# Expert stage of a two-layer block: pairs of token tiles, the inner layer made transposed

**Profiler page.** How to read it: one execution, slowest core, us unless ns; L and a number is a source line. 1 busy time by engine, 2 the same in 40 slices (tenths; PEclk the granted TensorE clock), 3 DMA queues, 4 the chain that set the end, 5 groups by cost and what they waited for, 6 DMA issues and landing times. The chain is left out here.

```text
span 3870.3 us, 60915 instructions
## 1 busy us (share of the span) xinstructions
PE 3350.1 (87%) x17120; PEld 1831.0 (47%) x17121; DVE 2496.0 (64%) x6032; ACT 1541.9 (40%) x2093; POOL 1302.2 (34%) x1668
## 2 busy tenths in 40 slices
PE   4999997887885999999699799999999653899998
PEld 3666665664552444444355323333333242566665
DVE  2555564885665878787255588888888376344444
ACT  0333322333442555555343246666666421111111
POOL 1354443224553333333365500000000144244444
PEclk7999998998996999999899889999999876999999
DMA  2000000002337333332255732222222375222221
GB/s 86 19 17 17 20 15 11 10 11 78 110 109 142 104 110 104 104 107 80 73 200 190 193 79 84 88 82 81 83 85 63 121 279 207 79 65 65 64 65 46
DMA packets 252796, 343.32 MB, mean 89 GB/s; under 512 B 36258, under 2 KB 214546, under 8 KB 252562
## 3 DMA queue, kind: packets, MB, share of 16 engines
q1 hardware_dynamic: 239826, 302.06, 25.8%
q0 software_dynamic: 9024, 36.86, 2.5%
q10 hardware_dynamic: 3840, 3.15, 0.7%
HBM read 211.66 MB, written 129.74 MB: 88 GB/s over the span
## 5 line engine op out<-in xcount | busy, mean ns | idle before, releaser
L1641 DVE TENSOR_REDUCE full_mx<-full_psS 128x1 f32<-128x512 f32 x1024 | 649.4, 686 | 63.2 <-PE full_psS L1499 60.8
L1597 ACT ACTIVATE full_pT<-full_psT 128x1024 f32<-128x1024 f32 x512 | 496.2, 1021 | 219.4 <-PE full_psT L1521 216.4
L1201 ACT ACTIVATE causal_pT<-causal_psT 128x1024 f32<-128x1024 f32 (+3 forms) x512 | 334.3, 705 | 233.1 <-PE causal_psT L1129 232.5
L1499 PE MATMUL full_psS<-full_ks,full_qs 96*128 96x512 bf16 x1024 | 361.9, 398 | 19.9 <-DMA full_ks<-parts_dram 19.7
L1309 POOL TENSOR_SCALAR_AFFINE_SELECT causal_pT<-causal_pT 128x256 f32<-128x256 f32 x512 | 205.0, 406 | 408.8 <-ACT causal_pT L1201 404.7
L1252 DVE TENSOR_REDUCE causal_mx<-causal_psS 128x1 f32<-128x384 f32 (+1 forms) x512 | 306.1, 620 | 37.4 <-PE causal_psS L1111 34.0
L1107 PE MATMUL causal_psS<-causal_ks,causal_qs 96*128 96x128 bf16 (+3 forms) x1024 | 282.0, 314 | 39.5 <-DMA causal_ks<-parts_dram 20.3
L1521 PE MATMUL full_psT<-full_qs,full_ks 98*128 98x512 bf16 x1024 | 304.2, 382 | 8.0 <-issue 4.2
L1538 PE MATMUL full_psO<-full_pT,full_vp 128*32 128x512 f32 x2048 | 273.6, 606 | 0.2
L1687 POOL TENSOR_TENSOR full_vp<-full_vd,full_one 128x1024 f32<-128x1024 f32 x16 | 30.3, 1892 | 722.2 <-DMA full_vd<-v_dram 722.2
L1499 PEld LDWEIGHTS full_psS<-full_ks,full_qs 96*128 96x128 bf16 x1024 | 94.5, 97 | 337.6 <-DVE full_mx L1641 236.1
(11 more groups left out here) (262 smaller groups left out, 5874.5 us busy)
## 6 DMA issues: line engine op xcount, KB each, us to landing
exp_rt<-rows_dram SPq DMA_DIRECT2D x68, 386.0 KB, 3.0
parts_dram<-rot_parts SPq DMA_DIRECT2D x16, 1536.0 KB, 6.0
causal_qs<-parts_dram SPq DMA_DIRECT2D x384, 64.0 KB, 2.2
parts_dram<-mid_parts SPq DMA_DIRECT2D x16, 1536.0 KB, 5.9
full_qs<-parts_dram SPq DMA_DIRECT2D x384, 64.0 KB, 2.2
causal_ks<-parts_dram SPq DMA_DIRECT2D x360, 64.0 KB, 2.2
full_ks<-parts_dram SPq DMA_DIRECT2D x360, 64.0 KB, 2.2
x_res<-in_x SPq DMA_DIRECT2D x16, 512.0 KB, 4.1
```

The costliest lines, as they stand in the source:

```text
L1201: nc.scalar.activation(pT[:, u % 2, 2 * pr:2 * pr + 2, first_q(kt):T], psT[:, pr, :, first_q(kt):T], ACT.Exp, scale=HD ** -0.5).then_inc(e ...
L1499: last = nc.tensor.matmul(out, qs[p][0:KS, h, qt * P:(qt + 1) * P], ks[p][0:KS, h, 0:seen(qt)], start=True, stop=not causal)
L1597: nc.scalar.activation(pT[:, u % 2, 2 * pr:2 * pr + 2, first_q(kt):T], psT[:, pr, :, first_q(kt):T], ACT.Exp, scale=HD ** -0.5).then_inc(e ...
L1641: nc.vector.reduce_max(mx[:, qt, h:h + 1], psS[:, bank(b - 1, False, ("S", n)), 0:seen(qt)], axis=AX.X).then_inc(max_done, 1)
```

**Starting point.**

| what | before |
|---|---|
| median of 3 runs | 3867.23 us (3862.62 to 3868.51) |
| profiled execution: time, span | 3872.0 us, 3870.3 us |
| TensorE busy, whole span | 3350.1 us (87%) |
| TensorE busy, 3500 to 3600 us | 100.00 us of 100, granted clock 1.00 |
| VectorE, ScalarE, GpSimd busy, 3500 to 3600 us | 45.65, 17.13, 43.15 us |
| transfers, 3500 to 3600 us | 64 GB/s |
| transfers, 3180 to 3220 us (routing) | 236 GB/s |
| ScalarE, one copy of 128x256 out of PSUM | 0.384 us |
| ScalarE, one Relu of 128x1024 out of PSUM | 1.024 us |
| VectorE, one pass of the LayerNorm, 128x256 | 0.485 us |
| GpSimd, one pass of 128x256; issue of one scatter | 0.728 us; 1.058 us |
| TensorE, weight load for one output matmul (in its shadow); the output matmuls, by their number | 0.190 us; 230.6 us for 1008 |

**Task.**

```python
x = _layer_norm(src + attn, ln1_g, ln1_b)
keys = (x @ router_w + router_b)[..., 0]
expert_idx = jnp.remainder(jnp.floor(keys).astype(jnp.int32), N_EXPERTS)
ff_out = jnp.zeros_like(x)
for e in range(N_EXPERTS):
    h = jax.nn.relu(x @ W1[e] + b1[e])
    y = h @ W2[e] + b2[e]
    ff_out = ff_out + jnp.where((expert_idx == e)[..., None], y, 0.0)
return _layer_norm(x + ff_out, ln2_g, ln2_b)
...
x = x + gb * _L1_ffn_ref(h, ...)
```

**Change tried.** The expert stage works on 35 pairs of tiles (256 rows), 32 for the tokens and 3 for incomplete ones. The inner layer is made transposed: a block of 128 columns of W1 is the stationary side, the transposed x of the pair the moving side, so inner units stand on the partitions, the bias is one number for each partition and goes into ScalarE's Relu, and the transposes of the inner layer and VectorE's bias addition are gone. W1 is loaded for each pair (1 MB) instead of once for each expert. Padding rows are written by 5 plain transfers of 256 rows from the SyncE queue. The LayerNorm, gate and residual work on pairs, one pair's rsqrt, normalization and scatter after the other.

```diff
-ROW_X1, ROW_X, ROW_GATE, ROW_ID, ROW = 0, C, 2 * C, 3 * C, 3 * C + 4
+ROW_X1, ROW_ID, ROW_X, ROW_GATE, ROW = 0, C, C + 4, 2 * C + 4, 3 * C + 4
+PAIR = 2 * P
...
-                for w, n in ((k.moe_w1, "moe_W1"), (k.moe_w2, "moe_W2")):
-                    sp.dma_start(w[:, bass.ds(i, 1)].rearrange("p o k f -> p (o k) f"),
-                                 d[n][bass.ds(i, 1)].rearrange("o (k p) f -> p (o k) f", p=P)).then_inc(k.moe_loaded, 16)
+                sp.dma_start(k.moe_w2[:, bass.ds(i, 1)].rearrange("p o k f -> p (o k) f"),
+                             d["moe_W2"][bass.ds(i, 1)].rearrange("o (k p) f -> p (o k) f", p=P)).then_inc(k.moe_loaded, 16)
...
-        PADS = 2 * NE
-        w1, w2 = k.moe_w1, k.moe_w2
-        b1 = sb("b1", [P, NE, FF])
+        PADS = NE + 1
+        w2 = k.moe_w2
+        w1 = [sb(f"w1_{i}", [P, CB, FF]) for i in range(RING)]
+        b1 = sb("b1", [P, NE, FB])
...
-        rt = [sb(f"rt{i}", [P, ROW]) for i in range(RING)]
-        x1T = [sb(f"x1T{i}", [P, CB, P]) for i in range(2)]
-        hid = sb("hid", [P, FF])
-        hidT = sb("hidT", [P, FB, P])
-        t = [sb(f"t{i}", [P, C]) for i in range(RING)]
-        stats, mv = sb("stats", [P, 6]), sb("mv", [P, 2, 2])
+        rt = [sb(f"rt{i}", [P, 2, ROW]) for i in range(RING)]
+        x1T = sb("x1T", [P, CB, PAIR])
+        hidT = sb("hidT", [P, FB, PAIR])
+        t = [sb(f"t{i}", [P, 2, C]) for i in range(RING)]
+        stats, mv = sb("stats", [P, 2, 6]), sb("mv", [P, 2, 2, 2])
         pool_pause = sb("pool_pause", [P, 1])
-        ve, rstd, pause = sb("ve", [P, 1]), sb("rstd", [P, 2]), sb("pause", [P, 1])
-        psX, psH, psT = ps("psX", [P, CB, P]), ps("psH", [P, 2, T]), ps("psT", [P, FB, P])
-        psY = ps("psY", [P, C])
+        ve, rstd, pause = sb("ve", [P, 2]), sb("rstd", [P, 2, 2]), sb("pause", [P, 1])
...
-            for src, ap in (("moe_b1_rows", b1), ("moe_b2_rows", b2)):
-                sp.dma_start(ap[:], d[src].partition_broadcast(P)).then_inc(loaded, 16)
+            sp.dma_start(number[:], d["number"][:, 0:NT]).then_inc(plan_loaded, 16)
+            sp.dma_start(b1[:], d["moe_b1_cols"].rearrange("p (e f) -> p e f", e=NE)).then_inc(loaded, 16)
+            sp.dma_start(b2[:], d["moe_b2_rows"].partition_broadcast(P)).then_inc(loaded, 16)
             for n, ap in rowb.items():
                 sp.dma_start(ap[:], d["rows"][ROWS.index(n)].partition_broadcast(P)).then_inc(loaded, 16)
 
+            def clear_rows(first):
+                sp.dma_start(k.rows_dram[first, :].rearrange("(s q) c -> q s c", q=P),
+                             pad[:].unsqueeze(1).to_broadcast([P, 2, ROW])).then_inc(padded, 16)
+
             def load(c, i, p):
-                row = sp.value_load(row_of[0:1, bass.ds(c, 1)], min_val=0, max_val=k.ROWS_ALL - P)
-                if i is not None:
-                    sp.wait_ge(scattered[p], 16 * i)
-                sp.dma_start(rt[p][:], k.rows_dram[bass.ds(row, P), :]).then_inc(rt_loaded[p], 16)
-
+                row = sp.value_load(row_of[0:1, bass.ds(c, 1)], min_val=0, max_val=k.ROWS_ALL - PAIR)
+                if not (isinstance(i, int) and i == 0):
+                    sp.wait_ge(scattered[p], 32 * i)
+                sp.dma_start(rt[p][:], k.rows_dram[bass.ds(row, PAIR), :].rearrange("(s q) c -> q s c", q=P)
+                             ).then_inc(rt_loaded[p], 16)
+                e = sp.value_load(expert_of[0:1, bass.ds(c, 1)], min_val=0, max_val=NE - 1)
+                sp.dma_start(w1[p][:], d["moe_W1"][bass.ds(e, 1)].rearrange("o (k p) f -> p (o k) f", p=P)
+                             ).then_inc(w1_loaded[p], 16)
+
+            sp.wait_ge(pads_ready, 1)
+            for e in range(NE):
+                clear_rows(bass.ds(sp.value_load(free[0:1, e:e + 1], min_val=0, max_val=k.ROWS_ALL - PAIR), PAIR))
+            clear_rows(slice(NE * k.CAP, NE * k.CAP + PAIR))
             sp.wait_ge(plan_done, 1)
             sp.wait_ge(padded, 16 * PADS)
             for p in range(RING):
-                load(p, None, p)
-            with sp.Fori(1, rounds) as i:
+                load(p, 0, p)
+            with sp.Fori(1, rounds - 1) as i:
                 for p in range(RING):
                     load(RING * i + p, i, p)
+            for p in range(units(True)):
+                load(RING * (rounds - 1) + p, rounds - 1, p)
...
-            def hidden_bias(c):
-                e = dve.value_load(expert_of[0:1, bass.ds(c, 1)], min_val=0, max_val=NE - 1)
-                for n in range(2):
-                    dve.wait_ge(hid_ps, 2 * c + n + 1)
-                    if n == 0:
-                        dve.wait_ge(hT_ps, c)
-                    nc.vector.tensor_tensor(hid[:, n * T:(n + 1) * T], psH[:, n, :],
-                                            b1[:, bass.ds(e, 1), n * T:(n + 1) * T].rearrange("p o f -> p (o f)"),
-                                            ALU.add).then_inc(hid_done, 1)
 
             def moments(c, p):
                 e = dve.value_load(expert_of[0:1, bass.ds(c, 1)], min_val=0, max_val=NE - 1)
-                dve.wait_ge(y_done, c + 1)
-                nc.vector.tensor_tensor(t[p][:], psY[:], rt[p][:, ROW_X1:ROW_X1 + C], ALU.add).then_inc(t_done, 1)
+                dve.wait_ge(y_done, 2 * c + 2)
+                nc.vector.tensor_tensor(t[p][:], psY[:], rt[p][:, :, ROW_X1:ROW_X1 + C], ALU.add).then_inc(t_done, 1)
                 dve.wait_ge(t_done, c + 1)
-                nc.vector.tensor_tensor(t[p][:], t[p][:], b2[:, bass.ds(e, 1), :].rearrange("p o f -> p (o f)"),
...
             def normalize(c, p):
 
                 dve.wait_ge(rstd_done, c + 1)
-                nc.vector.scalar_tensor_tensor(t[p][:], t[p][:], mv[:, p % 2, 0:1], rowb["l1_ln2_g"][:],
-                                               ALU.subtract, ALU.mult).then_inc(zg_done, 1)
+                for s in range(2):
+                    last = nc.vector.scalar_tensor_tensor(t[p][:, s, :], t[p][:, s, :], mv[:, p % 2, s, 0:1],
+                                                          rowb["l1_ln2_g"][:], ALU.subtract, ALU.mult)
+                last.then_inc(zg_done, 1)
                 dve.wait_ge(zg_done, c + 1)
-                nc.vector.scalar_tensor_tensor(t[p][:], t[p][:], rstd[:, p % 2:p % 2 + 1], rowb["l1_ln2_b"][:],
-                                               ALU.mult, ALU.add).then_inc(z_done, 1)
-
-            def round_(i, first=False, last=False):
-                for p in range(RING):
-                    c = RING * i + p
-                    if not (first and p == 0):
-                        normalize(c - 1, (p - 1) % RING)
-                    if not (last and p == RING - 1):
-                        hidden_bias(c + 1)
-                    moments(c, p)
+                for s in range(2):
+                    last = nc.vector.scalar_tensor_tensor(t[p][:, s, :], t[p][:, s, :], rstd[:, p % 2, s:s + 1],
+                                                          rowb["l1_ln2_b"][:], ALU.mult, ALU.add)
+                last.then_inc(z_done, 1)
+
+            def round_(i, last=False):
+                for p in range(units(last)):
+                    moments(RING * i + p, p)
+                    normalize(RING * i + p, p)
 
             dve.wait_ge(loaded, 64)
-            hidden_bias(0)
-            round_(0, first=True)
+            round_(0)
...
@@ -2481,53 +2479,50 @@
                 pe.wait_ge(rt_loaded[p], 16 * (i + 1))
                 pe.wait_ge(xT_done, c)
                 for cb in range(CB):
-                    last = nc.tensor.transpose(psX[:, cb, :], rt[p][:, ROW_X1 + cb * P:ROW_X1 + (cb + 1) * P],
-                                               k.ident[:])
+                    for s in range(2):
+                        last = nc.tensor.transpose(psX[:, cb, s * P:(s + 1) * P],
+                                                   rt[p][:, s, ROW_X1 + cb * P:ROW_X1 + (cb + 1) * P], k.ident[:])
                 last.then_inc(xT_ps, 1)
 
-            def hidden(c, p, e):
+            def hidden(c, i, p):
+                pe.wait_ge(w1_loaded[p], 16 * (i + 1))
                 pe.wait_ge(xT_done, c + 1)
-                for n in range(2):
-                    pe.wait_ge(hid_done, 2 * c)
+                pe.wait_ge(hid_done, FB * c)
+                for f in range(FB):
+                    if f >= FB // 2:
+                        pe.wait_ge(hid_done, FB * c + f - FB // 2 + 1)
                     for cb in range(CB):
-                        last = nc.tensor.matmul(psH[:, n, :], x1T[p][:, cb, :],
-                                                w1[:, bass.ds(e, 1), cb, n * T:(n + 1) * T].rearrange("p o f -> p (o f)"),
+                        last = nc.tensor.matmul(hidden_block(f), w1[p][:, cb, f * P:(f + 1) * P], x1T[:, cb, :],
                                                 start=(cb == 0), stop=(cb == CB - 1))
                     last.then_inc(hid_ps, 1)
 
-            def transpose_hidden(c):
-                pe.wait_ge(hid_done, 2 * c + 2)
```

(161 more changed lines are left out.)

9 lines of the change are left out of this document (5 added, 4 removed).

**Estimate beforehand.** The prediction took TensorE's stream to bound the expert stage: 40 us saved on pairs, head +1, fill -4, tail +6, about -37 us in sum. With a few us kept for waits it predicted 3833 us, range 3822 to 3850.

**Outcome.** The edit saved 1.4% of the run time.

The kernel after takes 3811.48 us (3806.42 to 3816.34, 4 runs) against 3867.87 us: a ratio of 0.9855, interval 0.9837 to 0.9872, so 56 us less where 34 had been forecast. The change wins as forecast, but the size is off.

What follows compares the result with a forecast made beforehand.

Steps and rivals of the forecast that it cites:

- What leaves TensorE's stream leaves the time, because TensorE is busy without a gap: Expert stage: TensorE sets the pace from 3340 us on, so removing two groups of 0.87 us a pair shortens the time.
- GpSimd's loop: Expert stage: GpSimd's serial rsqrt, normalization and scatter take about 9 us a pair and should not bind.
- the bandwidth: Expert stage: transfers rise to about 145 GB/s, below the routing stage's 236 GB/s, and should not bind.
- The sum: Whole change: stream, head, fill and tail add up to about -37 us, with a few us kept for waits.
- the steady stream: Expert stage: 35 pairs take 507 us against 547 us for 68 tiles, 40 us saved.
- The few us kept for waits: New TensorE stream: a few us held back from the saving of about 37 us.
- A tile takes 8.04 us, a pair will take 14.5: TensorE, expert stage: two tiles cost 16.08 us; a new pair costs 0.44 + 7.02 + 7.02, about 14.5 us.
- A simpler fill saves 4 us: Start of the expert stage: the new fill has no transposes between, -4 us.
- Head and tail: Expert stage ends: head +1 us for padding and first loads, less the bias broadcast; tail +6 us because pairs double most of it.
- The waits for each block on TensorE may lay weight loads bare, 3910 us: TensorE: about 12 waits a pair each bare a 0.19 us load, 2.3 us a pair, about 3910 us; slower had chance 0.03.

**Why the forecast was right in direction and too small.**

**The main cause.** For each pair of tiles, 16 transposes of inner units left TensorE's stream, and the same change doubled the rows in the ring of 4 buffers that hold a tile from its load to its scatter. Both were needed. With seven of the eight transposes of each tile taken out of the kernel before, and nothing else, the time stayed: ratio 0.9993 (0.9984 to 1.0003). With 8 row and result buffers in place of 4, and nothing else, it was 0.9978 (0.9967 to 0.9989). With both together it was 0.9855 (0.9838 to 0.9871), the ratio of the change itself (0.9855, 0.9837 to 0.9872). With 16 transposes of a constant put back into each pair of the kernel after it took 3871.6 us, all of the gain gone; with 2 pairs in its ring instead of 4, as many rows as before, it took 4128.6 us.

**"What leaves TensorE's stream leaves the time, because TensorE is busy without a gap": failed for the kernel it was read from.** A row buffer is loaded again only when its rows have gone through output, LayerNorm and scatter. The x of a tile is transposed two tiles ahead of its output, so with 4 buffers this loop has the time of two tiles. Once TensorE no longer held it up, it took 16.16 us in the turn that was read, 8.08 us a tile (8.04 on average), while TensorE's own work with all transposes was 7.98 us a tile. Two limits stood almost on top of each other. The sign was in the trace before: 21 waits of the transposes of x for row loads, 5.3 us in all. That the new order did not run into this limit is owed to pairs, to which the forecast gave no part in it; to that extent the right direction was luck. The forecast checked GpSimd's loop (9 us estimated) and the bandwidth, but not the time in which a buffer comes free; in the new order that time has room, and TensorE shows no wait.

The Trainium skill ("Perfetto Trace Analysis", Optimization Strategy) says that a gap that keeps repeating on an engine that should be saturated can mean that there is no room for the next tile, the number of buffers being one reason. The traces agree once the transposes are out (waits of up to 1.9 us, gone with 8 buffers), but in the kernel before the gaps were at most 0.4 us.

**The sum: too small by several terms, not by one.** The two profiled executions are 61 us apart, the medians 56; 34 had been forecast. Of the 61 us the steady stream gave 44 (forecast 40), the end of the row waits 5.5 (not in the sum), the fill 4.6 (forecast 4), the routing stage 4.8 (not in the sum); head and tail cost 3.8 (forecast 7). Another 5.8 lie ahead of the routing and are not put down to the change. The few us kept for waits were not needed.

**"A tile takes 8.04 us, a pair will take 14.5": mis-sized.** The pair takes 14.25 us. The output group had been priced at 3.51 us, read at one tile; undisturbed, 16 such matmul instructions take 3.45. The 0.25 us are 9 us over 35 pairs. The tile was priced too high as well: without row waits it takes 7.98 us, as the kernel before with 8 buffers shows. Undisturbed, the kernel before needs 68 x 7.98 = 543 us and the kernel after 35 x 14.25 = 499 us: 44 us, where the forecast had 40.

**"A simpler fill saves 4 us": about right.** The stretch from the first inner layer to the last output took 11.7 us more than 68 undisturbed tiles in the kernel before, 6.1 us more with 8 buffers, and 1.5 us more than 35 pairs in the kernel after. So the fill gave 4.6 us, and 5.5 us are the row waits, which the forecast did not know.

**The routing stage was left out of the sum, and W1's 4 MB left that stage.** It took 228.4, 229.9, 229.1 and 228.1 us in the four profiles with these loads and 223.6, 225.6, 224.5 and 223.6 us in the four without: 4.6 us on average. Counted from the start of the stage, the two groups are 0.6 us apart when the first expert's weights are asked for and 3.3 us when the last are, so most of the lead arises while the loads run. That it is the loads is likely, but no run put them back alone.

**Head and tail.** For the head, from the start of the stage to the first inner layer, +1 us was forecast, and it is 0: the rows of the first unit come 3 us sooner, but its inner layer then waits for W1 (4.2 us from transpose to inner layer instead of 1.2). For the tail, from the last output on, +6 us was forecast, and it is +3.8, since an operation on twice the rows took less than twice the time (GpSimd 1.27 us against 0.73).

**"The waits for each block on TensorE may lay weight loads bare, 3910 us": did not come.** With 12 such waits a pair in its program TensorE shows no idle time for them, and even twice as many weight loads, with the inner layer in halves of 128 columns, cost only 0.24 us a pair.

**What to carry to other kernels.**

Beside the busiest engine, add up the turn of each ring: from a buffer's first reader through everything that must end before it is loaded again, to the load's landing, divided by the units in between. Here that lay about one per cent above the engine's own time (8.04 to 8.08 us against 7.98), and taking work off the engine brought nothing until the ring was deeper; short waits for loads on a full engine were the sign. And read a period over many units, not from one.

**What the runs showed of the hardware.**

A float32 matmul shows as two instructions. With 128 columns each and a weight load before each, 64 such instructions took 7.14 us, 0.112 us each; with 256 columns each, 32 took 6.91 us, 0.108 us for each 128 columns. Loads that show 0.19 us each overlap one another. The Trainium skill ("TensorE: Matmul & The Clock Gate", Back-to-back issue gap) says that the spacing comes from matmul and load together, in a pipeline, and its formula for a load of 128 columns (LDWEIGHTS) gives an estimate of 0.107 us. The 0.112 us here lie 5% above that; the 0.081 us that the Trainium skill gives there for 128 columns in a stream was not reached with float32.

With 2 buffers of pairs, TensorE's granted clock fell with the waits of 6.5 us in each pair: over 200 us it was 0.80 of full. The transposes behind a wait ran at 0.50 (1.2 GHz), the output group behind them, 6.08 us long, at 0.58 on average, and the inner layer and the pair's other output group, 3.62 us long, at 1.00 (2.4 GHz). Stretch and length, busy time of TensorE, weight loads, VectorE, ScalarE and GpSimd, then the granted clock:

```profile
3500.00:3700.00 200.00, 142.09 (x563) 119.89 (x561) 33.12 (x88) 35.83 (x74) 49.35 (x61) 0.80 0.25 86
...
3605.91:3606.81 0.90, 0.90 (x4) 0.90 (x5) 0.00 (x0) 0.00 (x0) 0.00 (x0) 0.50 0.90 323
3606.81:3612.73 5.92, 5.92 (x18) 4.81 (x18) 0.00 (x0) 0.60 (x1) 0.00 (x0) 0.58 0.25 101
3612.73:3619.63 6.90, 6.90 (x33) 6.09 (x32) 4.14 (x11) 3.31 (x7) 2.02 (x3) 1.00 0.00 0
3619.63:3623.20 3.57, 3.57 (x17) 2.85 (x15) 0.00 (x0) 0.47 (x1) 2.95 (x5) 1.00 0.00 1
```

In the other kernels the granted clock was 1.00 from 3400 to 3780 us, so the clock has no part in the gain.
